# Zero products between two filter blocks, an earlier copy of turned tokens, and routing in one piece

**Trace summary.** One profiled execution on the slowest core, in us unless ns is written; L12 is line 12 of the kernel. 1 busy time (PEld: TensorE's weight loads), 2 busy tenths in 40 slices (PEclk: granted clock), 3 DMA queues, 4 the chain that ended last, 5 costly groups with the idle time before them and its releaser, 6 DMA issues.

```text
span 286.7 us, 5279 instructions
## 1 busy us (share of the span) xinstructions
PE 272.1 (95%) x1773; PEld 223.1 (78%) x1773; DVE 220.7 (77%) x471; ACT 175.2 (61%) x618; POOL 159.9 (56%) x239
## 2 busy tenths in 40 slices
PE   8699989989999998969999999999999999999993
PEld 7588878667697786754979697978878696977993
DVE  5895999898997869882799699969888774975701
ACT  2409584967628868662896688578677863540333
POOL 4967943993898765746377758666956110110112
PEclk9899999999999999995999999999999999999999
DMA  6980000002996000940059008500940493097102
GB/s 186 404 238 12 1 0 0 0 2 95 419 421 251 0 0 5 392 195 2 0 202 392 1 7 342 247 0 23 422 185 2 160 402 104 22 410 234 37 2 73
DMA packets 14874, 42.23 MB, mean 147 GB/s; under 512 B 1792, under 2 KB 9600, under 8 KB 10752
## 3 DMA queue, kind: packets, MB, share of 16 engines
q1 hardware_dynamic: 14560, 41.83, 38.7%
q10 hardware_dynamic: 288, 0.07, 0.1%
HBM read 39.53 MB, written 2.36 MB: 146 GB/s over the span
## 4 chain that ended last, share of the span: by engine, by line
PE 69%; DVE 16%; DMA 5%; ACT 5%; issue 2%; POOL 1%; SPq 1%; POOLq 0%; DVEq 0%; ACTq 0%
PE ps L644 33%; PE ps L521 6%; PE ps L617 5%; PE ps L597 5%; PE ps L606 4%; PE ps L640 4%; PE ps L630 4%; DMA first<-gates 3%; PE ps L549 3%; DMA third<-in_fwd 2%; DVE third L1616 2%; DVE second L1434 2%; PE ps L571 1%; PE ps L481 1%; DVE stats L1502 1%
## 5 line engine op out<-in xcount | busy, mean ns | idle before, releaser
L644 PE MATMUL ps<-w_out,third 128*128 128x128 f32 x704 | 89.6, 275 | 0.1
L644 PEld LDWEIGHTS ps<-w_out,third 128*128 128x128 f32 x704 | 83.9, 192 | 0.5 <-DVE third L1616 0.5
L1616 DVE TENSOR_TENSOR third<-ps,first 128x512 f32<-128x512 f32 x88 | 54.2, 682 | 2.9 <-DMA first<-gates 2.6
L876 ACT ACTIVATE first<-ps 128x512 f32<-128x512 f32 x32 | 19.1, 597 | 29.7 <-PE ps L597 16.9
L1226 POOL TENSOR_TENSOR ve<-ssq,eps 128x4 f32<-128x4 f32 x15 | 3.0, 201 | 58.9 <-ACT xy L908 58.8
L644 PE MATMUL ps<-w_out,second 128*128 128x128 f32 x192 | 26.7, 275 | 0.0
L640 PEld LDWEIGHTS ps<-w_out,first 128*128 128x128 f32 x128 | 20.5, 192 | 6.7 <-issue 6.7
L640 PE MATMUL ps<-w_out,first 128*128 128x128 f32 x128 | 24.7, 275 | 0.0
L644 PEld LDWEIGHTS ps<-w_out,second 128*128 128x128 f32 x192 | 24.0, 192 | 0.0
L1604 DVE TENSOR_TENSOR first<-ps,first 128x512 f32<-128x512 f32 x16 | 11.0, 688 | 16.6 <-PE ps L606 15.5
L521 PE MATMUL ps<-second,third 128*128 128x256 f32 x96 | 22.3, 381 | 0.8 <-issue 0.8
(11 more groups left out here) (247 smaller groups left out, 615.7 us busy)
## 6 DMA issues: line engine op xcount, KB each, us to landing
first<-gates SPq DMA_DIRECT2D x32, 1024.0 KB, 8.5
out<-xy SPq DMA_DIRECT2D x7, 256.0 KB, 3.5
xy<-in_L_attn_x SPq DMA_DIRECT2D x2, 512.0 KB, 8.0
w_out<-in_L_ffn_w SPq DMA_DIRECT2D x2, 512.0 KB
third<-in_inv SPq DMA_DIRECT2D x1, 896.0 KB, 8.9
xy<-in_L_attn_x SPq DMA_DIRECT2D x2, 384.0 KB, 8.4
third<-in_fwd SPq DMA_DIRECT2D x2, 256.0 KB, 5.2
third<-in_fwd SPq DMA_DIRECT2D x1, 384.0 KB, 7.5
```

The source lines that it names most:

```text
L644: last_ = mm(target[:, at], hs[(EXPERTS * n + e) % 16][:, at], w_out[l][:, 1 + e], start=False, stop=(e == EXPERTS - 1))
L876: run(sil[kind], gate_ps[:], ACT.Silu).then_inc(silu_done, 1)
L1616: tt(hs[(EXPERTS * n + e) % 16], rows[:], wbc[n % 2][:, e], MUL).then_inc(scaled, 1)
```

**Timings so far.**

| what | value |
|---|---|
| median of three runs (lowest to highest) | 284.14 us (284.12 to 285.81) |
| the profiled execution, span | 286.7 us |
| TensorE busy, share of the span | 272.1 us, 95% |
| VectorE busy | 220.7 us, 77% |
| ScalarE busy | 175.2 us, 61% |
| mean granted TensorE clock | 0.980 |
| granted clock at 12 to 13, 13 to 14, 14 to 15, 15 to 16 us | 0.64, 0.50, 0.50, 0.65 |
| granted clock at 128 to 130, 130 to 134, 134 to 136 us | 0.58, 0.50, 0.71 |
| granted clock at 100 to 128 and at 136 to 138 us | 1.00 |
| TensorE, last expert product of unit 3 ends | 126.21 us |
| TensorE, products of a shared gate and a shared up (L597, L606) at full clock | 0.86 us each |
| TensorE, logits of one batch (L571) at full clock | 0.57 us |
| ScalarE, one logits copy (L883), one silu (L876) | 0.47 us, 0.60 us |
| chain that ended last, by engine | PE 69%, DVE 16%, DMA 5%, ACT 5% |

**Task.**

```python
x = _layernorm(x + _L0_attn_ref(x, L0_attn_t))      # causal FFT convolution with 512 taps t
x = _layernorm(x + _L0_ffn_ref(x, ...))             # shared SwiGLU + top-2 of 8 experts
x = _layernorm(x + _L1_attn_ref(x, ...))            # complex decay convolution (a scan)
x = _layernorm(x + _L1_ffn_ref(x, ...))             # as the second, other weights

def _L0_ffn_ref(x, w_shared_in, w_shared_out, w1_shared, w2, w_gate, gate_bias):
    fx = x.reshape(S, Cx)
    shared_out = _swiglu(fx @ w_shared_in) @ w_shared_out
    probs = jax.nn.softmax(fx @ w_gate + gate_bias, axis=-1)
    top_val, top_idx = jax.lax.top_k(probs, K)                       # K = 2, E = 8
    wdense = jnp.zeros((S, E), probs.dtype).at[jnp.arange(S)[:, None], top_idx].add(top_val)
    hid = _swiglu(fx @ w1_shared)
    for e in range(E):
        routed_out = routed_out + wdense[:, e:e + 1] * (hid @ w2[e])
```

**Change tried.** TensorE gets five more products of zeros into the bank `to_ch`, after filter block 1 and ahead of its wait for the second part of the forward matrices. In slot 3 ScalarE copies both turns of batch 3 (units 6 and 7) ahead of the squares of the third norm of unit 0; before, the second copy stood behind them. In slot 2 VectorE runs the second half of batch 2's routing right behind the first half, and no longer after the third scaled row of unit 3.

```diff
@@ TensorE
             pe.wait_ge(fwd_made, 1)
             filter_block(0)
             filter_block(1)
+            keep_running(5)
             pe.wait_ge(fwd_made, 4)
             filter_block(2)
             filter_block(3)
@@ ScalarE, slot(n)
-                if n in TURN_SLOT:
-                    copy_channels(1, TURN_SLOT[n][0])
+                for k in TURN_SLOT.get(n, ()):
+                    copy_channels(1, k)
                 if 0 <= n - 3 < GROUPS:
                     squares3(n - 3)
-                if n in TURN_SLOT:
-                    copy_channels(1, TURN_SLOT[n][1])
@@ VectorE, slot(n), where n is in NEXT_TURN
                     moments1(ln1_piece(TURN_SLOT[n + 1][0]))
                     hidden(n + 1, 1)
                     route_first(ROUTE_SLOT[n - 1])
-                    between[2] = lambda: route_second(ROUTE_SLOT[n - 1])
+                    route_second(ROUTE_SLOT[n - 1])
```

**Predicted.** TensorE was taken to bound the kernel in the first and third place of the change; 1.5 + 4.7 + 0.3 = 6.5 us off 284.14 us gave 277.6 us, range 275.6 to 280.8 us.

**After the run.** The edit saved 1.2% of the run time.

| | before | after |
|---|---|---|
| median of five runs (lowest to highest) | 284.14 us (283.66 to 285.81) | 281.20 us (280.68 to 281.62) |
| ratio, 95% interval | | 0.9878 [0.984, 0.9917] |
| span of the profiled execution | 286.7 us | 278.8 us |
| mean granted TensorE clock in it | 0.980 | 1.000 |

The change made the kernel 1.2% faster. The forecast of 277.6 us had the direction and was 3.6 us too low; its range of 275.6 to 280.8 us misses the measured median by 0.4 us. Two numbers do not fit each other: the medians are 2.9 us apart and the spans 7.9 us. In every run whose span is listed, the time is about 2.0 us longer than the span (280.82 us and 278.8 us for the profiled execution after). The profiled execution of before thus took about 288.7 us (an estimate), 4.6 us above its median and above all five timed ones.

The account below looks back on a forecast made before the run.

Parts of the forecast that it names:

- the 4.7 us for the earlier copy: Slot 3: TensorE's 2.64 us idle and clock fall go; routed gate product 5.4 us earlier, less 0.7 us: 4.7 us.
- The zero products, 1.5 us forecast: Start: five products fill TensorE's 2.59 us idle at no cost and should hold its clock; VectorE passes on 1.5 us.
- the forecast deduction of 0.7 us: Behind the routed gate product, to 222 us: scan, third norm and routing fit closely, so 0.7 us comes off 5.4 us.
- The routing in one piece, 0.3 us forecast: Batch 2: gates ready before TensorE turns them, where it waited 0.55 us; they land some 0.4 us earlier: 0.3 us gain.
- the strongest way to slower: Later turns of gates: new TensorE waits, each with a clock fall (2.9 us); three leave 286.5 us. Slower by over 1%: 0.02.
- The 2.9 us for a fall near 129 us: Price given to each new clock fall at later turns of gates, like that at 128 us: 2.9 us each.

**Why the prediction was right in direction and too large in size.**

The kernel became 2.9 us faster (ratio 0.9878, interval 0.984 to 0.9917), and 6.5 us was forecast. The main cause of the gain is the earlier copy of batch 3's second turn, which takes away TensorE's idle ahead of the logits (2.64 us in the profile before, none after): alone it gave 281.89 us for 283.69 us (ratio 0.9937). The five zero products alone gave 282.47 us (ratio 0.9972, with no change just inside its interval), and the routing in one piece alone 284.24 us (ratio 1.0008).

The step that failed was to read one profiled execution as the typical one, and the term of the sum that suffered most is the 4.7 us for the earlier copy, which measured 1.8 us alone. The profile before had a span of 286.7 us, and the median time was 284.14 us. A time is about 2.0 us longer than its span here, so that execution took about 288.7 us, longer than any of its five timed ones. What made it long were the very things that the change removes: two falls of TensorE's clock from 1.00 to 0.50, near 12 us and near 129 us, and a transfer of gates that landed late. Of 101 executions of the kernel before on two chips, 59 had a mean clock below 0.9955, but only two were near the 0.980 of the profile (0.979 and 0.982). That the profile was a long execution the prediction could have seen, since the span of 286.7 us stood beside times of 284.12 to 285.81 us.

Point by point:

- **The zero products, 1.5 us forecast.** The mechanism held. In the profiles with a fall near 12 us, slot 1 begins at 84.56 to 85.32 us, and without one at 83.03 to 83.95 us (leaving out profiles in which TensorE was held up there by late gates of the first batch, or by nine zero products), so a fall costs up to 2.1 us between the two first profiles, more than the forecast. But it comes in a part of the executions: by their clock, in 6 of 12 with only the copy moved (281.14 us without it, 283.07 us with it), and in 3 of 11 with copy and routing. No kernel with the zero products showed a fall at that place in a profile, and 71 of their 77 executions kept a mean clock of 0.996 or more. The term of the sum is therefore a cost times a share. In the medians it was 1.2 us with the zero products alone, and 0.1 us when they were taken out of the changed kernel (0.8 and 0.4 us by the ratios).
- **The earlier copy, 4.7 us forecast.** The schedule was worked out rightly for the profiled execution: the routed gate product came 5.5 us earlier against the end of unit 3 (5.4 us forecast), and the forecast deduction of 0.7 us did not come; from slot 1 to slot 5 the two first profiles differ by 5.76 us (60.65 and 54.89 us). In three other profiles with ScalarE's and VectorE's order of slot 3 as before, that stretch took 56.0 to 56.6 us, for 54.9 to 55.0 us with the copy ahead: 1.1 to 1.7 us. TensorE idled 1.10, 1.33 and 1.66 us there and not 2.64 us, and its clock did not fall. The reason is upstream: the squares in front of the copy followed tokens that VectorE added only behind rows waiting for the gates' transfer, and that transfer varies: in these four profiles VectorE waited 0.31, 0.55, 0.87 and 1.82 us for it, each time about 0.8 us less than TensorE idled. When VectorE added the tokens ahead of those rows, with ScalarE's order unchanged, the kernel took 281.57 us for 284.49 us, and TensorE idled 0.19 us although VectorE waited 1.45 us.
- **The routing in one piece, 0.3 us forecast.** No gain shows: the ratio of 1.0008 has an interval from 0.9972 to 1.0045, which could hide a term of 0.3 us, but the traces show no place for one. The forecast read the 0.55 us that the weight load of the gates' turn waited as time lost. The product itself started 26.23 us behind slot 1 before the change and 26.22 us after it, since the shared gate product in front of it ran until then, and the gates' way back was issued 28.66 and 28.67 us behind slot 1, not 0.4 us earlier. Split as before in the changed kernel, the routing gave 281.48 us for 281.10 us; the ratios (0.9934 and 0.9895) are further apart, since five of its 12 executions took over 283 us. In the one of these that was profiled the time was lost before this routing begins; for the others that stays open. A wait that another instruction of the same engine covers is not a gain.
- **New falls at the later turns of gates, the strongest way to slower.** Three falls at 2.9 us each on 277.6 us would give 286.3 us, where the forecast wrote 286.5 us. They did not come: from slot 5 to the end all 14 profiles take 140.8 to 141.0 us. A fall in another place did come, near 76 us, in an execution that took 285 us, when VectorE got the gates of the first batch late. The 2.9 us for a fall near 129 us fit the two profiles of the kernel before: 4.0 us between them from slot 1 to slot 5, less 1.0 us of longer idle, is about 3 us, an estimate from one execution. No experiment shows that price by itself. With the idle there made longer, 3 of 12 executions had a low clock, and none of 12 when it was filled with products, but no profile caught one.

"TensorE: Matmul & The Clock Gate" of the Trainium skill, in its section "What's actually happening", says that the clock is lowered when the array has been idle and given back by activity. The traces agree: every fall that cost time came behind gaps of TensorE (2.19, 2.59, 2.64 and 3.24 us before the clearest four), and none of the eight profiles with zero products at 8 to 10.7 us had one there.

**What to carry to other kernels.**

Before a profile is turned into a forecast, hold its span and mean clock against the timed runs; where it lies above them, ask which of its waits were in that execution only, and multiply the gain of removing those by their share. A wait that hangs on a transfer has a spread: take the reordering that frees the busiest engine from it, since that also narrows the times (280.6 to 281.6 us in 11 executions of the changed kernel, the zero products being part of that, 282.2 to 287.1 us in 25 of the kernel before; 280.7 to 283.5 us in 12 with the copy alone). A short fill of zero products in front of a known wait costs nothing as long as it ends before the wait does; here four products more cost 1.2 us.

**What the runs showed of the hardware.**

- Idles of TensorE of 2.19, 2.59 and 3.24 us near 9 to 11 us were followed by a fall of the clock to 0.50, one of 2.44 us was not, nor were those of 1.71 and 1.98 us. The length alone does not decide it.
- The same first seven products of zeros (14 instructions in the trace, from 1.17 us on) took 4.84 to 6.13 us in the 14 profiles: they start at half speed, and the moment at which the clock rises differs from execution to execution, and with it the length of the wait behind them. The granted clock of the profile reads 1.00 there all the same; the half speed shows only in the starts, seven instructions in the first 2.83 us, where ten later ones take 2.16 us. At half speed each microsecond of delay costs half a microsecond, so these 1.29 us are a spread of some 2.6 us of the moment, an estimate. The section "What you observe" of the same page of the Trainium skill gives half a microsecond to either side. This case does not agree: it spreads more widely here.
- The landing of the gates is a second source of spread, with the clock at 1.00: VectorE waited 2.02 us for the first gates in one profile, which put slot 1 back by 2.3 us, and not at all in others. Executions with the zero products alone and a mean clock of 0.997 or more ran from 281.3 to 284.6 us.
